# Cross attention in a fused decoder layer: probabilities turned in 32x32 blocks by VectorE, value product on sixteen 32x32 TensorE tiles

## The chip, the cores and the metric

One core of one Trainium2 chip runs one program. The metric is the device time of an execution in microseconds (us). The engines are TensorE (PE in the profile, its weight loads PEld), VectorE (DVE), ScalarE (ACT), GpSimd (POOL) and SyncE (SP), which issues loads. SBUF is the on-chip memory of 128 partitions, PSUM the banks that TensorE writes.

## The reference

A decoder layer on x of 4 x 2048 x 512 floats: causal self attention, cross attention to 154 context rows, a mixture-of-experts FFN, and a layer norm behind each. The change concerns the cross attention, with 16 heads of 32 numbers:

```python
v = (values @ Wv.T).reshape(N, -1, H, D)
k = (keys @ Wk.T).reshape(N, -1, H, D)
q = (query @ Wq.T).reshape(N, Sq, H, D)
scores = jnp.einsum('nqhd,nkhd->nhqk', q, k)
scores = jnp.where(mask == 0, jnp.float32(NEG), scores)
attn = jax.nn.softmax(scores / jnp.sqrt(jnp.float32(D)), axis=-1)
out = jnp.einsum('nhqk,nkhd->nqhd', attn, v).reshape(N, Sq, E)
return out @ Wo.T
```

Everything is fp32. Where a product of 512-long rows is done in a faster format, each operand is split into a high and a low part (`_hi`, `_lo`) and three products are added (`product`, L55 to L57).

## The kernel before, in words

`attention_part` does the self attention (and, at its start, keys and values of the context for all four batches), up to about 1302 us of the run. `post_part` does the rest in 16 groups of 512 queries (four tiles of 128, four groups per batch). It is a software pipeline: while group q makes its queries (stage Q), group a is in cross attention (A), m in output product, layer norm and gate (M), f in the FFN (F). Its loop, `QAMF` in L873, runs 13 times; shorter bodies stand before and behind it.

The order of the work is written by hand in `SCHEDULE` (L664). Each of its eight rows holds one score step; every engine runs the whole list, in its order, and does what of each step is its own. So what stands behind a waiting step on an engine waits too. SP's loads had an order of their own, in its `body`.

A score step n (n = 2c + pair, 0 to 7) covers head group c (four heads) and one pair of query tiles, so eight (tile, head) rows of 154 scores per partition:

- `scores.n`: TensorE multiplies queries and keys on four 32-row tiles (L1073) into the four banks of `p_scores`. There is one such tile, so the next step must wait until VectorE has read it.
- VectorE's `masked_scores` (L1253, `DVE_ANT_0`) adds the mask, writes `post_probs` and takes the maximum, eight times; L1256 makes `post_shift` of it and with that releases `p_scores` and the exponentials.
- `exps.n.0` and `.1`: ScalarE's eight exponentials with their sums (L1173).
- `norm.n`: VectorE's reciprocal of the sums (L1262), then GpSimd multiplies the probabilities by it (L974 twice, and L976 for the 26 end keys into `probs_end`).
- `pT.n.0` to `.2`: TensorE turns the probabilities through the identity (eight products L1083, two of the ends L1087) into the two banks `p_trp`, which the other transposes (x1T, x2T, hT) share; ScalarE copies them to `post_pT` (L1163, L1166).
- `pv.c`, after two steps: four products of 128 keys (L1098) and one of the ends (L1100) into a bank of `p_mmp`, shared with the other products. `oT.c`: ScalarE copies the high part (L1178), VectorE takes the low part (L1267).

Other steps that the prediction names: `xq` and `qe` (queries: product, copy by ScalarE), `wo` (output product), `yv`, `yw`, `ye` (the FFN's products and their copy), `x1T`, `x2T`, `hT` (transposes of the layer's input, of the normed rows and of the hidden rows).

Beside these, VectorE has `ranks` (L1312 to L1329), `weigh` (L1343 to L1353), `moments` (L1297 to L1305), residual and batch norm of the output product (`wa`, L1275 to L1280), of the FFN (`ys`, L1360), and the low parts of the other transposes (L1234). SP loads keys, values, x1 and residuals (L882 to L940).

Of the kernel before, what the change touches and what calls it, by code (L numbers as in the profile page):

```python
# [27 lines left out]
P = 128  # L28
# [4 lines left out]
CREM = CTX - P  # L33
HEADS, DH = 16, 32
# [75 lines left out]
def attention_part(nc, xT, rest, ident, ready, ctx, fold, x_rows, xT_tiles, wqk_d, wvT_d, slope_d, x1_d):  # L110
# [80 lines left out]
    with ExitStack() as scope:  # L191
# [12 lines left out]
        with ExitStack() as early:  # L204
# [131 lines left out]
        def _(pool):  # L336


            pool.memset(ctx_vr[:], 0.0).then_inc(c_preset, 1)
# [27 lines left out]
            pool.dma_start(ctx["vm_d"].rearrange("b p n -> p b n"), ctx_vm[:]).then_inc(c_stored, 16)  # L367
            pool.dma_start(ctx["vr_d"].rearrange("b p n -> p b n"), ctx_vr[:].rearrange("p b c n -> p b (c n)")) \
                .then_inc(c_stored, 16)
# [122 lines left out]
        def _(act):  # L492
            for h in range(C):
                act.wait_ge(fold_full, h + 1)
                act.activation(folded[:, h, :], bank[4 + h][:, 0:GW], ACT.Copy).then_inc(fold_kept, 1)
            for c in range(C):
                for pair in range(2):
                    act.wait_ge(c_k_full, 2 * c + pair + 1)
                    act.activation(ctx_kT[:, 2 * pair:2 * pair + 2, c, :],
# [50 lines left out]
        def _(dve):  # L550
# [10 lines left out]
            dve.tensor_scalar(mask_row[:], mask_in[:], 0, NEG, ALU.is_equal, ALU.mult).then_inc(c_mask_made, 1)  # L561
            dve.wait_ge(c_preset, 1)
            for b in range(B):
                dve.wait_ge(c_v_full, b + 1)

                dve.tensor_copy(ctx_vm[:, b, :], bank[b][:])
                src = bank[4 + b][0:CREM, :].rearrange("p (c r d) -> p c r d", c=C, r=4)
                for r in range(4):
                    last = dve.tensor_copy(ctx_vr[32 * r:32 * r + CREM, b, :, r * DH:(r + 1) * DH], src[:, :, r, :])
                last.then_inc(c_v_kept, 1)  # L570
# [70 lines left out]
def post_part(nc, ident, ready, wg_d, x1_d, kT_d, vm_d, vr_d, mask_d, bg_d, alpha_d, gain_d, shift_d, out_d):  # L641
# [4 lines left out]
    TR = T * P  # L646

# [17 lines left out]
        pT.0.0 pT.0.1 xq.3 norm.1 qe.3 ranks pT.0.2 scores.2 x1T.0 wo.0 gate_exp exps.2.0 wa.0 wo.1 exps.2.1 wa.1 split.0  # L665
        pT.1.0 pT.1.1 wo.2 norm.2 weigh x1T.1 pT.1.2 x2.0 scores.3 x1T.2 wa.2 wo.3 x2.1 exps.3.0 pv.0 wa.3 exps.3.1 oT.0
        pT.2.0 pT.2.1 yv.0 norm.3 hT.0 pT.2.2 x2.2 scores.4 x1T.3 yw.0 ye.0 xq.0 x2.3 exps.4.0 qe.0 exps.4.1 split.1
        pT.3.0 pT.3.1 yv.1 norm.4 ys.0 hT.1 pT.3.2 scores.5 x2T.0 yw.1 ye.1 y.0 pv.1 exps.5.0 exps.5.1 oT.1
        pT.4.0 pT.4.1 yv.2 norm.5 ys.1 hT.2 pT.4.2 scores.6 x2T.1 yw.2 ye.2 y.1 gate.0 exps.6.0 ga.0 exps.6.1
        pT.5.0 pT.5.1 yv.3 norm.6 ys.2 hT.3 pT.5.2 scores.7 x2T.2 yw.3 ye.3 y.2 pv.2 exps.7.0 exps.7.1 oT.2 split.2  # L670
        pT.6.0 pT.6.1 gate.1 norm.7 ys.3 x2T.3 ga.1 pT.6.2 scores.0 xq.1 qe.1 y.3 gate.2 exps.0.0 ga.2 exps.0.1 split.3
        pT.7.0 pT.7.1 gate.3 norm.0 ga.3 pT.7.2 scores.1 tanh xq.2 moments exps.1.0 silu qe.2 pv.3 exps.1.1 oT.3
# [4 lines left out]
            wo.0 wa.0 wo.1 ranks wa.1 gate_exp x2.0 wo.2 wa.2 x2.1 wo.3 wa.3 x2.2 weigh x2.3 yv.0 hT.0 yw.0 ye.0 x2T.0 yv.1 ys.0  # L677
# [52 lines left out]
    with ExitStack() as scope:  # L730
# [149 lines left out]
        def _(sp):  # L880
# [53 lines left out]
            with sp.Fori(0, G - 3) as i:  # L934
                body(i + 1)
# [548 lines left out]
```

## Time and profile before

| | |
|---|---|
| median of 3 runs | 2807.65 us (2803.19 to 2808.95) |
| the profiled execution | 2808.98 us, its span 2807.5 us |
| TensorE busy, share of the span | 2558.5 us, 91% (weight loads 2014.1 us, 72%) |
| VectorE | 1367.5 us, 49% |
| ScalarE | 1199.2 us, 43% |
| GpSimd | 780.9 us, 28% |
| DMA | 133.43 MB, 48 GB/s in the mean |

Busy time is the union of an engine's instructions. A share is a mean over both parts, which have different limits, so the rows below are read stage by stage. The granted clock (PEclk) is the share of full TensorE speed in a stretch. In a timeline the brackets tell how long the engine had been idle, and which instruction's end it waited for.

### The profile page before, as it was taken

How to read it: one execution, taken by the hardware profiler on the slowest of the kernel's cores; microseconds unless marked ns; L12 is line 12 of the kernel's file. 1: busy time of each engine (PE TensorE's matmuls, PEld its weight loads, DVE VectorE, ACT ScalarE, POOL GpSimd, SP SyncE). 2: the span in 40 equal slices, each digit the busy share in tenths (PEclk: the TensorE clock that was granted, in tenths of full speed). 3: DMA queues.
4: the chain of work that ended last, by engine and by line, in shares of the span. 5: the costliest groups of instructions: out<-in, count | busy, mean ns of one | idle time of the engine just before them, and what ended most of it. 6: DMA issues, size and time to landing. Idle time of an engine off the chain costs nothing.

```text
span 2807.5 us, 45866 instructions
## 1 busy us (share of the span) xinstructions
PE 2558.5 (91%) x14248; PEld 2014.1 (72%) x14248; DVE 1367.5 (49%) x4703; ACT 1199.2 (43%) x3491; POOL 780.9 (28%) x1205
## 2 busy tenths in 40 slices
PE   8999999999999999996579899898998999988986
PEld 4778888887888888885356676666666666766665
DVE  1433344333433343333346666666666666666654
ACT  1321232212321232122666566655666666666641
POOL 2110011100110011001234544345444454434542
PEclk9999999999999999998799999999999999999988
DMA  3210021001210111004001111111111111111100
GB/s 138 100 44 31 23 65 57 30 23 44 71 38 23 34 65 42 27 23 134 20 24 48 55 48 46 40 45 55 45 49 31 54 55 44 51 40 45 40 23 30
DMA packets 59860, 133.43 MB, mean 48 GB/s; under 512 B 7586, under 2 KB 10787, under 8 KB 59684
## 3 DMA queue, kind: packets, MB, share of 16 engines
q1 hardware_dynamic: 43172, 77.01, 8.9%
q0 software_dynamic: 16512, 54.38, 5.5%
q8 instruction: 72, 1.18, 0.2%
q14 instruction: 104, 0.85, 0.1%
HBM read 93.78 MB, written 37.59 MB: 47 GB/s over the span
## 4 chain that ended last, share of the span: by engine, by line
PE 22%; DVE 13%; ACT 11%; issue 6%; POOL 1%; DMA 0%; DVEq 0%; SPq 0%; ACTq 0%; POOLq 0%
ACT post_probs L1173 7%; PE p_mmp L55 5%; PE p_mmp L56 5%; PE p_mmp L57 5%; DVE post_probs L1253 4%; PE p_trp L1040 2%; PE p_trp L1083 2%; PE p_scores L1073 2%; DVE post_oT_lo L1267 1%; DVE post_x1T_lo L1234 1%; ACT post_oT_hi L1178 1%; DVE post_hT_lo L1234 1%; DVE post_stats L1360 1%; ACT post_y L1197 1%; PE p_mmp L1100 1%
## 5 line engine op out<-in xcount | busy, mean ns | idle before, releaser
L1173 ACT ACTIVATE post_probs<-post_probs,post_shift 128x154 f32<-128x154 f32 x1024 | 420.2, 415 | 133.5 <-DVE post_shift L1256 121.1
L974 POOL TENSOR_TENSOR post_probs<-post_probs,post_inv_sum 128x512 f32<-128x512 f32 x256 | 261.4, 1040 | 395.9 <-DVE post_inv_sum L1262 395.7
L537 ACT ACTIVATE attn_pT_hi<-a_trp 128x512 fp32r<-128x512 f32 (+3 forms) x160 | 85.1, 533 | 548.9 <-PE a_trp L464 548.9
L1253 DVE CUSTOM_DVE_ANT_0 post_probs<-p_scores,post_mask_row 128x154 f32<-128x154 f32 x1024 | 253.5, 313 | 43.3 <-PE p_scores L1073 37.4
L55 PE MATMUL scores<-attn_xT_hi,attn_qT_lo 128*128 128x512 f32 (+3 forms) x640 | 229.6, 359 | 7.4 <-issue 4.8
L57 PE MATMUL scores<-attn_xT_hi,attn_qT_hi 128*128 128x512 f32 (+3 forms) x640 | 230.0, 359 | 0.0
L56 PE MATMUL scores<-attn_xT_lo,attn_qT_hi 128*128 128x512 f32 (+3 forms) x640 | 229.6, 359 | 0.0
L55 PE MATMUL a_mmp<-attn_v_hi,attn_pT_lo 128*128 128x512 f32 x544 | 222.6, 409 | 1.8 <-DVE attn_pT_lo L604 1.8
L57 PE MATMUL a_mmp<-attn_v_hi,attn_pT_hi 128*128 128x512 f32 x544 | 213.3, 392 | 0.0
L56 PE MATMUL a_mmp<-attn_v_lo,attn_pT_hi 128*128 128x512 f32 x544 | 212.2, 390 | 0.0
L612 DVE CUSTOM_DVE_ANT_0 attn_probs<-scores,attn_alibi 128x512 f32<-128x512 f32 (+3 forms) x160 | 97.9, 612 | 225.1 <-PE scores L57 219.5
L1173 ACT ACTIVATION_READ_ACCUMULATOR post_probs<-post_probs,post_shift 128x1 f32 x1024 | 195.0, 190 | 0.0
L1083 PEld LDWEIGHTS p_trp<-ident,post_probs 128*128 128x128 f32 x1024 | 121.2, 143 | 91.8 <-issue 82.9
L1083 PE MATMUL p_trp<-ident,post_probs 128*128 128x128 f32 x1024 | 139.2, 277 | 49.0 <-DVE post_x1T_lo L1234 45.8
L387 POOL DMA_DIRECT2D x<-attn_res x64 | 37.5, 586 | 470.5 <-DVE attn_res L634 452.1
L604 DVE TENSOR_TENSOR attn_pT_lo<-a_trp,attn_pT_hi 128x512 fp32r<-128x512 f32 (+3 forms) x160 | 97.0, 607 | 127.9 <-ACT attn_pT_hi L537 126.8
L1040 PE MATMUL p_trp<-ident,post_x 128*128 128x128 f32 x512 | 87.5, 298 | 67.9 <-DVE post_x1T_lo L1234 33.3
L382 POOL TENSOR_TENSOR attn_spread<-attn_moments,attn_eps 128x1 f32<-128x1 f32 x64 | 11.9, 187 | 462.0 <-DVE attn_moments L629 462.0
L55 PEld LDWEIGHTS scores<-attn_xT_hi,attn_qT_lo 128*128 128x128 f32 x640 | 120.7, 189 | 25.8 <-issue 8.4
L1163 ACT ACTIVATE post_pT<-p_trp 128x512 f32<-128x512 f32 x256 | 136.4, 586 | 2.4 <-PE p_trp L1083 2.4
L56 PEld LDWEIGHTS scores<-attn_xT_lo,attn_qT_hi 128*128 128x128 f32 x640 | 120.8, 189 | 17.4
L57 PEld LDWEIGHTS scores<-attn_xT_hi,attn_qT_hi 128*128 128x128 f32 x640 | 120.9, 189 | 15.6
(224 smaller groups left out, 6319.1 us busy)
## 6 DMA issues: line engine op xcount, KB each, us to landing
attn_x_in<-xT_tiles_in SPq DMA_DIRECT2D x64, 256.0 KB, 2.7
attn_res<-x_rows_in POOLq DMA_DIRECT2D x64, 256.0 KB, 2.9
x<-attn_res POOLq DMA_DIRECT2D x64, 256.0 KB, 2.4
post_x<-x SPq DMA_DIRECT2D x16, 1024.0 KB, 5.3
post_x_res<-x SPq DMA_DIRECT2D x64, 256.0 KB, 2.6
result<-post_y POOLq DMA_DIRECT2D x64, 256.0 KB, 2.4
post_kT<-ctx_kT SPq DMA_DIRECT2D x16, 308.0 KB, 3.6
post_vm<-ctx_vm SPq DMA_DIRECT2D x16, 256.0 KB, 3.0
```

The costliest lines, as they stand in the source:

```text
L55: pe.matmul(out, ll, rh, start=start, stop=False, skip_group_check=skip)
L56: pe.matmul(out, lh, rl, start=False, stop=False, skip_group_check=skip)
L57: return pe.matmul(out, lh, rh, start=False, stop=stop, skip_group_check=skip)
L537: act.activation(pT[m % 2][0][:, 0:w], trp[bank_of("tr", kind, key)][:, 0:w], ACT.Copy) \
L604: dve.tensor_tensor(pT_lo[:, 0:w], trp[k][:, 0:w], pT_hi[:, 0:w].bitcast(F32), ALU.subtract).then_inc(tr_free[k], 1)
L612: dve.tensor_tensor_reduce(probs[i % 2][:, start:start + w], scores[k][:, 0:w], bias[:, at:at + w], 1.0, CUT, ALU.add, ALU.max, chunk_max[ ...
L974: pool.tensor_tensor(main, main, inverse[:, first:first + 4].broadcast_to([P, 4, P]), ALU.mult).then_inc(probs_ready, 1)
L1040: last = pe.transpose(out[:, c * P:(c + 1) * P], src[:, c * P:(c + 1) * P], ident[:])
L1083: last = pe.transpose(out[:, r * P:(r + 1) * P], probs[at % 2][:, 4 * k + r, 0:P], ident[:])
L1163: act.activation(pT[:, 0:4, t * P:(t + 1) * P], trp[k][:].rearrange("p (r n) -> p r n", r=4), ACT.Copy).then_inc(tr_free[k], 1)
L1173: act.activation(head, head, ACT.Exp, bias=shift[:, at % 2, j:j + 1], scale=float(DH) ** -0.5, accum_out=row_sum[:, at % 2, j:j + 1]).then ...
L1253: dve.tensor_tensor_reduce(probs[n % 2][:, j, :], scores[:, j % 4, at:at + CTX], mask_row[:], 1.0, CUT, ALU.add, ALU.max, row_max[:, j:j + ...
```

## The change

The 154 keys are padded to 160, five blocks of 32 (padded keys are masked to the lowest value). `post_probs` becomes one tile of four steps, each laid out by block, then by tile and head. The new steps are:

- `tp.n`: VectorE takes the reciprocal as before and then transposes the step, 128 x 1280, in place in blocks of 32 x 32. GpSimd spreads the inverse sums to 32 columns each (`inv_wide`, 128 x 256).
- `inv.c`: TensorE turns `inv_wide` (four transposes) into a `p_trp` bank, ScalarE copies it to `inverse`.
- `pv.c`: for five blocks, four partition quarters and four heads a product of 32 x 32 weights with 128 columns, 80 in all, into the unused columns 384 to 511 of the `p_scores` banks. It waits for the next masked scores, and the scores after that wait for `om.c`.
- `om.c`: VectorE multiplies the output by `inverse` into `attended`. `oT.c`: ScalarE copies the high part from there, GpSimd takes the low part.

The transposes of probabilities, their copies and GpSimd's multiplies of the probabilities are gone. The values stand four times in SBUF, once per quarter, by four DMAs; SP's loads get places in `SCHEDULE` (`res`, `keys`, `rows`, `values`). At set-up the zeroing covers the padded keys too, and one copy takes the place of four for the end values.

```diff
     SCHEDULE = """
+        tp.1 xq.3 qe.3 ranks scores.2 values x1T.0 wo.0 gate_exp exps.2.0 wa.0 wo.1 exps.2.1 wa.1 split.0
+        tp.2 wo.2 res.0 weigh x1T.1 x2.0 scores.3 x1T.2 wa.2 wo.3 x2.1 exps.3.0 inv.0 pv.0 wa.3 om.0 exps.3.1 oT.0
+        tp.3 res.1 yv.0 hT.0 x2.2 scores.4 x1T.3 yw.0 ye.0 xq.0 x2.3 exps.4.0 qe.0 exps.4.1 split.1
+        tp.4 res.2 yv.1 ys.0 hT.1 scores.5 x2T.0 yw.1 ye.1 y.0 inv.1 pv.1 exps.5.0 om.1 exps.5.1 oT.1
+        tp.5 res.3 yv.2 ys.1 hT.2 scores.6 x2T.1 yw.2 ye.2 y.1 gate.0 exps.6.0 ga.0 exps.6.1
+        tp.6 yv.3 ys.2 hT.3 scores.7 x2T.2 yw.3 ye.3 y.2 inv.2 pv.2 exps.7.0 om.2 exps.7.1 oT.2 split.2
+        tp.7 keys gate.1 ys.3 x2T.3 ga.1 scores.0 xq.1 qe.1 y.3 gate.2 exps.0.0 ga.2 exps.0.1 split.3
+        tp.0 rows gate.3 ga.3 scores.1 tanh xq.2 moments exps.1.0 silu qe.2 inv.3 pv.3 om.3 exps.1.1 oT.3
...
+                for a in range(4):
+                    sp.dma_start(v[Q * a:Q * a + Q], v_d[bass.ds(b, 1)].rearrange("a (j k) n -> k (a j) n", k=Q)) \
+                      .then_inc(values_in, 16)
...
-                    if what == "norm":
+                    if what == "tp":
                         g = q if t == 0 else a
-                        k = t % 2
                         pool.wait_ge(inv_ready, g * NH + t + 1)
...
+                        pool.tensor_tensor(inv_wide[:, t % 4], sums.unsqueeze(3).broadcast_to(wide),
+                                           ones[:].unsqueeze(2).unsqueeze(3).broadcast_to(wide), ALU.mult) \
+                            .then_inc(inv_spread, 1)
+                    elif what == "oT":
+                        pool.wait_ge(oT_hi_ready, a * C + t + 1)
+                        pool.tensor_tensor(oT[1][:, t, :], attended[:], oT[0][:, t, :].bitcast(F32), ALU.subtract) \
+                            .then_inc(oT_ready, 1)
...
+                        pe.wait_ge(turned, a * NH + 2 * at + 2)
+                        if at < C - 1 or q is None:
+                            pe.wait_ge(s_out, a * NH + min(2 * at + 4, NH))
+                        else:
+                            pe.wait_ge(s_out, q * NH + 2)
+                        pe.sem_inc(passed, 1)
+                        steps = slice(2 * (at % 2), 2 * (at % 2) + 2)
+                        for j in range(BLOCKS):
+                            for quarter in range(4):
+                                rows = slice(Q * quarter, Q * quarter + Q)
+                                for r in range(4):
+                                    h = 4 * at + r
+                                    last = pe.matmul(scores[r * DH:(r + 1) * DH, quarter, OUT:OUT + P],
+                                                     v[rows, j, h * DH:(h + 1) * DH],
+                                                     probs[rows, steps, j, 2 * r:2 * r + 2, :],
+                                                     start=(j == 0), stop=(j == BLOCKS - 1), skip_group_check=True)
+                        last.then_inc(out_full, 1)
...
-                def inverse_sums(n):
+                def turn_blocks(n):
                     g = q if n == 0 else a
                     dve.wait_ge(exp_done, g * (EXPS * NH) + EXPS * (n + 1))
-                    dve.reciprocal(inv_sum[:, n % 2, :], row_sum[:, n % 2, :]).then_inc(inv_ready, 1)
...
+                    dve.reciprocal(inv_sum[:, n % 4, :], row_sum[:, n % 2, :]).then_inc(inv_ready, 1)
+                    step = probs[:, n % 4].rearrange("p b j n -> p (b j n)")
+                    dve.transpose(step, step).then_inc(turned, 1)
...
+                def normalised_output(c):
+                    dve.wait_ge(out_full, a * C + c + 1)
+                    k, n = bank_use("tr", kind, i, "inv", c)
+                    dve.wait_ge(tr_free[k], n + 1)
+                    dve.tensor_tensor(attended[:].rearrange("p (t a s) -> p a t s", t=T, a=4),
+                                      scores[:, :, OUT:OUT + P].rearrange("p a (t s) -> p a t s", t=T),
+                                      inverse[:].rearrange("p (a t s) -> p a t s", t=T, a=4), ALU.mult) \
+                       .then_inc(out_ready, 1)
```

## Rows read from the trace of the kernel before

**Rows 1.** Windows, loop: us, busy PE, PEld, DVE, ACT, POOL, PEclk, DMA share, GB/s.
```profile
1574.00:2627.00 1053.00, 952.84 (x6143) 721.78 (x6142) 664.36 (x2695) 657.33 (x2184) 479.52 (x684) 0.97 0.15 46
```

**Rows 2.** Windows, one group between ends of masked steps, columns as in rows 1.
```profile
2014.77:2031.53 16.76, 13.90 (x83) 9.86 (x81) 10.75 (x41) 7.21 (x24) 5.35 (x5) 1.00 0.10 33
2031.53:2042.75 11.22, 7.01 (x45) 5.75 (x46) 10.54 (x37) 6.85 (x23) 5.67 (x11) 0.91 0.17 47
2042.75:2055.15 12.40, 12.28 (x72) 8.31 (x71) 7.14 (x29) 7.26 (x24) 4.72 (x11) 0.94 0.15 43
2055.15:2066.34 11.19, 10.35 (x68) 8.18 (x72) 4.29 (x24) 7.72 (x25) 3.24 (x5) 1.00 0.00 0
2066.34:2075.73 9.39, 9.11 (x63) 6.45 (x63) 5.35 (x25) 6.79 (x23) 3.88 (x6) 1.00 0.07 28
2075.73:2085.04 9.31, 9.22 (x69) 7.64 (x71) 5.68 (x27) 6.31 (x23) 5.50 (x7) 1.00 0.07 28
2085.04:2095.97 10.93, 10.36 (x73) 7.89 (x73) 6.51 (x29) 6.89 (x23) 5.49 (x7) 1.00 0.48 132
2095.97:2103.56 7.59, 6.94 (x54) 5.90 (x53) 5.14 (x26) 5.67 (x20) 6.17 (x6) 1.00 0.18 70
```

**Rows 3.** Timeline of DVE: start us, us, engine, line, operation, idle before and releaser.
```profile
2019.40 0.69 DVE L1267 TENSOR_TENSOR post_oT_lo<-p_mmp,post_oT_hi 128x512 fp32r<-128x512 f32 x1 [1.36 <-ACT post_oT_hi L1178]
...
2045.77 0.69 DVE L1275 TENSOR_TENSOR post_x<-p_mmp,post_x_res 128x512 f32<-128x512 f32 x1 [0.74 <-PE p_mmp L57]
...
2048.45 0.69 DVE L1267 TENSOR_TENSOR post_oT_lo<-p_mmp,post_oT_hi 128x512 fp32r<-128x512 f32 x1 [0.93 <-ACT post_oT_hi L1178]
...
2052.34 0.43 DVE L1234 TENSOR_TENSOR post_hT_lo<-p_trp,post_hT_hi 128x256 fp32r<-128x256 f32 x1 [2.84 <-ACT post_hT_hi L1147]
...
2063.53 0.42 DVE L1234 TENSOR_TENSOR post_hT_lo<-p_trp,post_hT_hi 128x256 fp32r<-128x256 f32 x1 [0.79 <-ACT post_hT_hi L1147]
...
2071.02 0.69 DVE L1267 TENSOR_TENSOR post_oT_lo<-p_mmp,post_oT_hi 128x512 fp32r<-128x512 f32 x1 [3.61 <-ACT post_oT_hi L1178]
```

**Rows 4.** Groups by line in the loop: busy us, mean ns, idle before.
```profile
L1083 PE MATMUL p_trp<-ident,post_probs 128*128 128x128 f32 x768 | 104.1, 277 | 43.0 <-DVE post_x1T_lo L1234 43.0
...
L1087 PE MATMUL p_trp<-ident,post_probs_end 128*128 128x128 f32 x192 | 37.0, 274 | 7.8 <-ACT post_pT L1163 7.8
...
L1098 PE MATMUL p_mmp<-post_pT,post_vm 128*32 128x512 f32 x384 | 51.1, 605 | 0.0
...
L1100 PE MATMUL p_mmp<-post_pT,post_vr 128*128 128x512 f32 x96 | 54.0, 644 | 0.0
...
L1073 PE MATMUL p_scores<-post_kT,post_qT 32*128 32x154 f32 x1536 | 77.3, 315 | 0.0
...
L1173 ACT ACTIVATE post_probs<-post_probs,post_shift 128x154 f32<-128x154 f32 x768 | 315.2, 415 | 90.9 <-DVE post_shift L1256 80.8 <-ACT post_y L1197 6.6
...
L1253 DVE CUSTOM_DVE_ANT_0 post_probs<-p_scores,post_mask_row 128x154 f32<-128x154 f32 x766 | 189.7, 313 | 15.5 <-PE p_scores L1073 10.3 <-DVE post_rank L1329 3.4
...
L974 POOL TENSOR_TENSOR post_probs<-post_probs,post_inv_sum 128x512 f32<-128x512 f32 x192 | 196.0, 1040 | 252.6 <-DVE post_inv_sum L1262 252.6
...
L1360 DVE BATCH_NORM_STATS2 post_stats<-post_y 128x6 f32<-128x512 f32 x48 | 33.3, 694 | 0.6
...
L1163 ACT ACTIVATE post_pT<-p_trp 128x512 f32<-128x512 f32 x192 | 102.3, 586 | 0.0
```

**Rows 5.** DVE lines 1353 and 1314, loop and end: min/median/max ns.
```profile
L1353 DVE TENSOR_TENSOR post_hid<-post_hid,post_half_w x12: 2005/2007/2009, 1598.4 to 2564.7; 128x1024 f32<-128x1024 f32 x12
...
L1353 DVE TENSOR_TENSOR post_hid<-post_hid,post_half_w x3: 1226/1226/1226, 2649.4 to 2778.4; 128x1024 f32<-128x1024 f32 x3
...
L1314 DVE TENSOR_TENSOR post_both<-post_both,post_gains x12: 1040/1042/1045, 1584.2 to 2550.6; 128x64 f32<-128x64 f32 x12
```

**Rows 6.** Loop branches of PE's queue, lines 873 and 292: min/median/max ns.
```profile
L873 PEldq COMPARE_BRANCH  x13: 76/208/240, 1573.5 to 2627.3; - x13
...
L292 PEldq COMPARE_BRANCH  x3: 83/3342/3575, 386.3 to 996.1; - x3
```

More of the change, by code:

```diff
@@ L566, in _ @@
                 dve.tensor_copy(ctx_vm[:, b, :], bank[b][:])
[L567 to L570, printed above, removed]
+                dve.tensor_copy(ctx_ve[0:CREM, b, :], bank[4 + b][0:CREM, :]).then_inc(c_v_kept, 1)
             dve.wait_ge(c_k_kept, 8)
@@ L646, in post_part @@
     TR = T * P
+    OUT = 512 - P
     KINDS = {"Q": 1, "QAW": 1, "QAM": 1, "QAMF": G - 3, "AMF": 1, "MF": 1, "F": 1}
     SCHEDULE = """
[L665 to L672, printed above, removed]
+        tp.1 xq.3 qe.3 ranks scores.2 values x1T.0 wo.0 gate_exp exps.2.0 wa.0 wo.1 exps.2.1 wa.1 split.0
[6 more added lines that the diff above has]
+        tp.0 rows gate.3 ga.3 scores.1 tanh xq.2 moments exps.1.0 silu qe.2 inv.3 pv.3 om.3 exps.1.1 oT.3
     """
@@ L752, in post_part @@
         qT = sb("qT", [P, C, TR])
-        probs = [sb(f"probs{i}", [P, HALF, CTX]) for i in range(2)]
-        probs_end = [sb(f"probs_end{i}", [P, HALF, 32]) for i in range(2)]
-        pT = sb("pT", [P, 5, TR])
+        probs = sb("probs", [P, 4, BLOCKS, HALF, Q])
+        attended = sb("attended", [P, TR])
+        inv_wide = sb("inv_wide", [P, 4, 2, 4, Q])
+        inverse = sb("inverse", [P, TR])
         oT = split("oT", [P, C, TR])
@@ L932, in _ @@
             load_residual(0, 1)
-            body(0, first=True)
-            with sp.Fori(0, G - 3) as i:
-                body(i + 1)
-            body(G - 2, more=1)
-            body(G - 1, more=0)
-            for t in range(T - 2):
-                sp.wait_ge(mo_a_ready, (G - 1) * T + t + 1)
-                load_residual(G - 1, t + 2)
+            body("Q", 0, None, None, None, 0)
+            body("QAW", 1, 0, None, None, 0)
+            body("QAM", 2, 1, 0, None, 0)
+            with sp.Fori(0, G - 4) as i:
+                body("QAMF", i + 3, i + 2, i + 1, i, i)
+            body("QAMF", G - 1, G - 2, G - 3, G - 4, G - 4, more=False)
+            body("AMF", None, G - 1, G - 2, G - 3, 0)
+            body("MF", None, None, G - 1, G - 2, 0)
         @block.gpsimd
@@ L1076, in body @@
                         last.then_inc(s_full, 1)
-                    elif what == "pT":
-                        k = part[0]
-                        pe.wait_ge(probs_ready, a * (3 * NH) + (3 * at + k + 1))
-                        out = tr_bank(what, at, k)
-                        if k < 2:
-                            for r in range(4):
-                                last = pe.transpose(out[:, r * P:(r + 1) * P], probs[at % 2][:, 4 * k + r, 0:P], ident[:])
-                        else:
-                            ends = probs_end[at % 2][:].rearrange("p j n -> p (j n)")
-                            for t2 in range(2):
-                                last = pe.transpose(out[:, t2 * P:(t2 + 1) * P], ends[:, t2 * P:(t2 + 1) * P], ident[:])
+                    elif what == "inv":
+                        pe.wait_ge(inv_spread, a * NH + 2 * at + 2)
+                        out = tr_bank(what, at)
+                        for t in range(T):
+                            heads = inv_wide[:, (2 * at + t // 2) % 4, t % 2].rearrange("p r n -> p (r n)")
+                            last = pe.transpose(out[:, t * P:(t + 1) * P], heads, ident[:])
                         last.then_inc(tr_full, 1)
@@ L1371, in body @@
                         masked_scores(at)
-                    elif what == "norm":
-                        inverse_sums(at)
+                    elif what == "tp":
+                        turn_blocks(at)
                     elif what == "split":
```

176 lines of the change are left out of this document (79 added, 97 removed), and 6 rows, old and new, of the table STAGE.

## The prediction, made before the changed kernel was run

> **What bounds the kernel now.** The profiled execution took 2808.98 us around a span of 2807.5, the median of the three runs is 2807.65; I count in the span and give the result as a median. First the cross part cut out of the span. Twelve turns of its loop take 1053 us, with TensorE busy 953, VectorE 664, ScalarE 657, GpSimd 480 [rows 1]. By share TensorE seems to bound it, with 9.5% idle.
>
> Second, one group of 512 queries (88.8 us), cut where the eight masked-score steps end [rows 2]. The reader is to see that no interval has the same limit. The second is VectorE's (10.54 of 11.22 busy) and leaves TensorE idle for 4.2 us, and there its granted clock is 0.91. The fifth and sixth are TensorE's by count (9.11 of 9.39, 9.22 of 9.31). But third, the timeline of VectorE [rows 3] shows that it isn't only TensorE: before oT_lo in the fifth interval VectorE waits 3.61 us for ScalarE's copy, which stands behind eight exponentials. Eight exponentials of 0.415 us are 3.3 us, eight masked scores of 0.248 us each (189.7/766) with the shift about 2.2 [rows 4]. So each interval holds a ring, masked scores (VectorE), exponentials (ScalarE), normalisation and what is queued behind it (VectorE), next masked scores, with single score and shift buffers. Ring and TensorE are nearly equal, within some 0.3 us of 9.4. What is taken from TensorE alone buys little; what the change adds to VectorE lies on the ring.
>
> **The change part by part.**
> *TensorE.* Gone per head group: eight transposes and two for the ends for each of two steps, (104.1 + 37.0)/48 = 2.94 us, and the product, (51.1+54.0)/48 = 2.19 us [rows 4]. New: four transposes of inverse sums, 4 x 0.136 = 0.54, and 80 tile products, which fp32 makes 160 records of 128 columns. From below: column tiles four abreast take 51.1/48 = 1.06 us for eight records of 512 columns, 0.13 per 128 columns of the four, and if sixteen tiles run side by side five blocks in two passes take 1.4 us. From above: the score products' 0.050 us a record [rows 4] makes 8 us. I take 1.4, from the column tiles, since the old value product is these tiles with longer columns, while the scores run only four abreast. TensorE then has 4 x (5.13 - 1.94) = 12.8 us less per group by busy time, and is no longer the bound. Up to 3 us pv costs the sum no more: it lies beside the exponentials, and VectorE's om behind it has about 2 us to spare before the reciprocal.
>
> *VectorE.* Added in each of eight steps is a transpose of 1280 elements per partition. The trace has none. Nearest: a 1024-element pass takes 1226 ns undisturbed [rows 5], so about 0.19 + 1.04 ns an element, 1.5 us for 1280. Below: half of that, 0.74, if it takes two elements at a time; above: two passes, 2.8. I take 1.5, the nearest row's, 12 us a group, on the ring, since the output and the next masking stand behind it. The Trainium skill, "VectorE: DVE Perf Modes", section "The three transpose paths", gives 311 ns for 128x128 bf16 in 32x32 blocks; by it an estimate for ten such widths in one instruction lies between 1.4 us, with one start of 0.19, and 3.1, with ten, so a sum of 2760 or of 2960, and no run here shows one. oT_lo (0.69) goes to GpSimd, om takes the same 0.69 earlier, inside the exponentials. Two waits are new: om waits for pv, with the next reciprocal and transpose queued behind it, and scores.4, .6, .0 and .2 wait for om, since the output lies in the scores' banks. With pv under 3 us om is over before the exponentials are, an interval's half ahead of those scores.
>
> *GpSimd.* Two multiplies of 1040 ns and the ends go; one 256-wide spreading comes, about half of 1.04 [rows 4]. VectorE is freed by this: the line L1353 takes 2007 ns in the loop, beside the multiplies, and 1226 at the end, where there are none, and L1314 needs 1042 in the loop for 64 elements [rows 5]. That is 0.8 each; with one more line of the same look in ranks (L1316) and one in weigh (L1351) I take 1.55 us off each of the two stretches. The spreading starts with the transpose and is over before ranks begin. Were the transpose held up as these are, it would cost the 0.5 us of the spreading at each step; batch-norm statistics, with one input, keep 694 ns beside the multiplies [rows 4], so I take nothing for it.
>
> *ScalarE.* Three copies of turned probabilities a step go (586 ns the long ones [rows 4]), one of the inverse comes per head group, of the long ones' size, ahead of the exponentials or between their halves. Values come in four DMAs, not two, ordered ahead of their use by over an interval; SP's waits now follow the plan, and keys, rows and residuals are issued where their buffers come free, as before. Nothing, as long as the interval between issue and use covers them; if not, the wait is one landing a group, part of the rival of late work below.
>
> *The ring, interval by interval* (before in brackets [rows 2]; each gets +1.5 and loses what is named):
> 1 [16.76]: 1.36 wait for oT_hi [rows 3] goes, since pv.3 runs under moments; ranks lose 1.55; -1.4. VectorE's jump at the loop's end stays.
> 2 [11.22]: weigh loses 1.55; 0.
> 3 [12.40]: waits 0.93 for oT_hi and 2.84 for hT_hi [rows 3] go, as TensorE reaches yv and hT about 5 us earlier, and the 0.74 for wo [rows 3]; -3.0.
> 4 [11.19]: exponentials wait for q's copy as before; hT's wait of 0.79 [rows 3] goes, and 0.2 of waiting ahead of q's; +0.5.
> 5 [9.39]: the copy oT_hi (a long copy's size) and oT_lo (0.69 [rows 3]) leave the ring, the inverse's copy takes the place of a pT copy; +0.25.
> 6 [9.31]: two long pT copies ahead of the exponentials (1.17) and the wait for TensorE go; -0.25.
> 7 [10.93]: as 5, TensorE late no more; -0.1.
> 8 [7.59]: TensorE's scores come earlier by the two pT steps ahead of them, of which I count 0.6; +0.9.
> Sum -3.1. New hops between engines (turned, spread, inverse, out) I put at 0.1 us an interval, +0.9: **-2.2 us a group**, x13 = -29; three groups' worth outside the loop, 2.2 each and a little of TensorE's relief, -8. The first part is only touched by set-up on GpSimd, some 2 us more memset before work that waits for DMA: nothing. So -37, 2770.
>
> *Code size.* TensorE's loop branch here takes 208 ns [rows 6]; the same branch in the longer loop of the first part takes 3342 [rows 6]. The new body has 536 more product-and-load pairs (per group 640 + 16 come, 80 + 40 go) on top of 512 (6143/12 [rows 1]). Whether it behaves as the short or the long one no row says; I take the long one. The stall of 3.3 us falls after pv.3, when scores.2 is not due for some 12 us, so it costs nothing on the ring. Exposed, it would be 13 x 3.1 = 41 us, and the result 2807. The Trainium skill, "Runtime: NRT & Kernel Launch", section "Instruction fetch mechanics", says that TensorE's instruction memory holds 2048 instructions and that a taken branch out of it waits for a fetch; the two rows agree, and by it the new body of about 2200 would stall.
>
> **The rivals.**
> *TensorE was the bound and all its relief arrives*, 12.8 us a group: 2807 - 13 x 12.8 or about 2640. For it: 9.1 to 9.2 us busy of 9.3. Against: the ring's own 9.3. Chance 0.05.
> *Nothing in sum.* The hops cost 0.3 more each than I took, or the code stall is exposed: about 2807. Chance 0.09.
> *Slower, the transpose.* Its place: behind the reciprocal in every step, in front of everything else VectorE does. From 1.5 + 2.2/8 = 1.78 us it eats the gain; at two passes (2.8) it adds 1.3 x 8 = 10.4 a group, less 2.2: +8.2 x 15.5, 2934. Held up 0.5 us by the spreading: +1.8 a group, 2835. For it: no row shows a transpose. Against: the 1226 ns. Chance 0.14.
> *Slower, the tile products.* At 8 us TensorE has 4 x (8.54 - 5.13) = 13.6 us more a group, is the bound at 79.2 + 13.6 = 93 us busy, with 3 us of waits 96: +7.2 x 15.5, about 2920. For it: 0.050 us a record in the scores. Against: the column tiles. And between, TensorE waiting more at a lower granted clock (0.91 where it is now idle [rows 2]) or late with hT and wo behind pv: about 2830. Together 0.14.
> *The ring as summed.* Chance 0.58, its own range 2735 to 2800.
>
> **How the numbers follow.** The time is the ring's, 2770. Its range takes in hops of 0 to 0.3 us (-10 to +21 us), a transpose 0.2 off either way (20), half of the third interval's gain (20). The range for 8 in 10 reaches down to 2712, which takes in a transpose at 1.2 us and part of TensorE's relief, and up to 2850, which holds no change, the held-up transpose and the late TensorE, and leaves out two passes, the issue-bound product and the full relief. About 0.2%, 5.6 us, is what a measurement of this kernel can tell from no change. Faster: 0.58 + 0.05, 0.63; same 0.09; slower 0.14 + 0.14, 0.28.
>
> **What would show it.** Right: the transpose at 1.4 to 1.6 us; intervals between shifts of 15.4, 11.2, 9.4, 11.7, 9.6, 9.1, 10.8 and 8.5 and a little for hops; L1353's successor near 1226 ns; VectorE busy near 64 us a group (55.4 + 12 - 3.1) and TensorE near 66, TensorE waiting for VectorE in most rows. pv under 3 us from first to last record. Wrong: a transpose over 1.78 us; VectorE waiting for TensorE's output product; TensorE busy over 90% still; a granted clock in the loop below 0.95; keys or values landing after the score or product that needs them; a stall of TensorE's branch that a VectorE wait follows.

## The result and the profile after

The changed kernel takes 2914.57 us in the median (2906.45 to 2928.93, 4 runs), the kernel before 2808.3 beside it: a ratio of 1.0386, 95% interval 1.0342 to 1.0430. It is 106 us slower where 2770 had been forecast.

The page of the changed kernel, its busy line and its instruction queues (columns: packets, MB, share of 16 engines), and below it the same queue on the page of the kernel before:

```profile
PE 2539.4 (87%) x22824; PEld 2048.2 (71%) x22824; DVE 1480.8 (51%) x4819; ACT 1078.9 (37%) x3171; POOL 607.4 (21%) x1014
...
q8 instruction: 209, 3.42, 0.5%
```

```profile
q8 instruction: 72, 1.18, 0.2%
```

TensorE is busy for less time than before (2539 us, 2558.5 before) with 8,576 more product records (each product of pv is two). What grew is what is brought in to be executed: 209 packets of 16 KB (3.42/209 MB) on queue 8, not 72. Between 1600 and 2600 us, inside the loop, they are 104, and none in the kernel before.

The same windows as [rows 2], one group cut where the eight masked steps end, in the changed kernel:

```profile
1962.47:1980.32 17.85, 10.97 (x201) 8.37 (x202) 10.37 (x42) 6.43 (x22) 4.42 (x3) 0.81 0.34 78
1980.32:1992.94 12.62, 11.55 (x69) 9.07 (x67) 10.54 (x37) 6.01 (x20) 2.81 (x9) 1.00 0.14 42
1992.94:2003.47 10.53, 8.96 (x202) 6.88 (x202) 8.47 (x30) 6.45 (x22) 4.05 (x10) 1.00 0.19 54
2003.47:2014.77 11.30, 9.60 (x58) 7.56 (x58) 5.43 (x25) 6.54 (x22) 1.35 (x3) 1.00 0.00 0
2014.77:2025.29 10.52, 9.36 (x208) 7.37 (x207) 6.64 (x27) 6.18 (x22) 3.21 (x5) 1.00 0.08 28
2025.29:2034.38 9.09, 8.09 (x57) 6.58 (x55) 6.82 (x28) 5.13 (x20) 3.65 (x5) 1.00 0.08 29
2034.38:2047.79 13.41, 11.16 (x214) 9.38 (x213) 7.77 (x30) 6.16 (x21) 4.85 (x6) 0.87 0.37 104
2047.79:2056.03 8.24, 6.91 (x51) 5.73 (x49) 6.02 (x28) 4.48 (x17) 4.56 (x4) 1.00 0.20 76
```

Intervals 4, 6 and 8 are within 0.4 us of the forecast (11.7, 9.1, 8.5). The excess lies in 1, 3, 5 and 7, the four that hold a value product (about 200 products each), and in 2, right behind 1. What waits there is told by TensorE's and VectorE's waits in 1600 to 2700 us (line waited for, releaser: us in total, times, longest):

```profile
PE p_scores L1108 <- issue: 73.2, 46, 2.5
PE p_mmp L58 <- issue: 51.0, 23, 4.0
...
DVE post_attended L1279 <- PE p_scores L1108: 108.1, 41, 4.3
```

TensorE stops in the middle of each pv and behind the loop's branch with no releaser, and VectorE waits for pv. TensorE's timeline from pv.2 to the next turn (start, us, line, count, idle before) shows both:

```profile
2034.55 1.99 PE L1108 MATMUL p_scores<-post_probs,post_v 32*32 32x128 f32 x136
2038.79 0.71 PE L1108 MATMUL p_scores<-post_probs,post_v 32*32 32x128 f32 x24 [2.25 <-issue]
...
2056.18 1.86 PE L1108 MATMUL p_scores<-post_probs,post_v 32*32 32x128 f32 x124 [1.48 <-DVE post_shift L1265]
2059.61 1.24 PE L1108 MATMUL p_scores<-post_probs,post_v 32*32 32x128 f32 x36 [1.58 <-issue]
2064.23 0.79 PE L58 MATMUL p_mmp<-post_x1T_hi,post_wq_lo 128*128 128x512 f32 x1 [3.37 <-issue]
2064.82 0.63 PE L59 MATMUL p_mmp<-post_x1T_lo,post_wq_hi 128*128 128x512 f32 x1
2065.24 0.63 PE L60 MATMUL p_mmp<-post_x1T_hi,post_wq_hi 128*128 128x512 f32 x1
```

After 136 records pv.2 stands still for 2.25 us, pv.3 after 124 for 1.58, and the query product behind the branch starts 3.37 us late and then runs at a record each 0.43 us: the granted clock is 0.50 there (2064.23 to 2069.09 us), the 1.2 GHz level; at 1.00 (2051.30 to 2054.00 us) a record takes 0.23 us. Behind the pause in pv.2 it is 0.50 too (2040 to 2042 us), so a pause costs its own length and slower products after it. In turn after turn the stops come after the same records: 158 in pv.0, 146 in pv.1, 136 in pv.2, 124 in pv.3. These came out as priced in the forecast: the loop's branch on TensorE, the transpose, and L1314's and L1353's successors, freed of the multiplies [rows 5, 6] (min/median/max ns):

```profile
L879 PEldq COMPARE_BRANCH  x13: 79/3637/3911, 1586.5 to 2731.3; - x13
```

```profile
L1273 DVE STREAM_TRANSPOSE post_probs<-post_probs x128: 1457/1460/1465, 1331.7 to 2794.4; 128x1280 f32<-128x1280 f32 x128
```

```profile
L1326 DVE TENSOR_TENSOR post_both<-post_both,post_gains x11: 224/225/227, 1687.2 to 2637.8; 128x64 f32<-128x64 f32 x11
...
L1365 DVE TENSOR_TENSOR post_hid<-post_hid,post_half_w x12: 1224/1226/1228, 1608.2 to 2654.7; 128x1024 f32<-128x1024 f32 x12
```

### The profile page after: what moved, and what is told of

Read it like the earlier page. It is cut to its first block, busy times and chain, and to the rows that moved or that the text cites. A ratio compares the mean times of both kernels' runs of the same rounds, so it can differ in the third digit from the quotient of the medians.

```text
span 2905.0 us, 61711 instructions
## 1 busy us (share of the span) xinstructions
PE 2539.4 (87%) x22824; PEld 2048.2 (71%) x22824; DVE 1480.8 (51%) x4819; ACT 1078.9 (37%) x3171; POOL 607.4 (21%) x1014
## 3 DMA queue, kind: packets, MB, share of 16 engines
q1 hardware_dynamic: 49828, 89.84, 10.9%
q8 instruction: 209, 3.42, 0.5%
## 4 chain that ended last, share of the span: by engine, by line
PE 26%; DVE 11%; issue 11%; ACT 6%; POOL 1%; DMA 0%; DVEq 0%; SPq 0%; ACTq 0%; POOLq 0%
PE p_mmp L58 6%; PE p_scores L1108 6%; PE p_mmp L59 5%; PE p_mmp L60 5%; ACT post_probs L1179 5%; DVE post_probs L1262 3%; PE p_scores L1082 2%; PE p_trp L1046 2%; DVE post_probs L1273 2%; DVE post_stats L1372 1%; PE p_trp L1091 1%; PE p_mmp L1144 1%; DVE post_hT_lo L1240 1%; DVE post_stats L1289 1%; DVE post_x L1287 1%
## 5 line engine op out<-in xcount | busy, mean ns | idle before, releaser
L1179 ACT ACTIVATE post_probs<-post_probs,post_shift 128x160 f32<-128x160 f32 x1024 | 424.6, 420 | 142.9 <-DVE post_shift L1265 137.1
L1108 PE MATMUL p_scores<-post_probs,post_v 32*32 32x128 f32 x10240 | 178.6, 298 | 153.7 <-issue 115.4
L1262 DVE CUSTOM_DVE_ANT_0 post_probs<-p_scores,post_mask_row 128x160 f32<-128x160 f32 x1024 | 259.9, 320 | 20.9 <-PE p_scores L1082 17.9
L1108 PEld LDWEIGHTS p_scores<-post_probs,post_v 32*32 32x32 f32 x10240 | 133.8, 107 | 190.9 <-issue 182.2
L1273 DVE STREAM_TRANSPOSE post_probs<-post_probs 128x1280 f32<-128x1280 f32 x128 | 186.9, 1460 | 0.0
L58 PE MATMUL p_mmp<-post_x1T_hi,post_wq_lo 128*128 128x512 f32 x256 | 122.9, 480 | 61.1 <-issue 55.5
L1082 PE MATMUL p_scores<-post_kT,post_qT 32*128 32x160 f32 x2048 | 117.9, 338 | 21.6 <-DVE post_shift L1265 10.9
L977 POOL TENSOR_TENSOR post_inv_wide<-post_inv_sum,post_ones 128x256 f32<-128x256 f32 x128 | 78.9, 616 | 230.3 <-DVE post_inv_sum L1271 229.3
```

What stands on the lines that cost most here:

```text
L58: pe.matmul(out, ll, rh, start=start, stop=False, skip_group_check=skip)
L977: pool.tensor_tensor(inv_wide[:, t % 4], sums.unsqueeze(3).broadcast_to(wide), ones[:].unsqueeze(2).unsqueeze(3).broadcast_to(wide), ALU.m ...
L1082: last = pe.matmul(scores[:, r, t2 * KEYS:(t2 + 1) * KEYS], qT[rows, c, t * P:(t + 1) * P], kT[rows, c, :], start=True, stop=True, skip_gr ...
L1108: last = pe.matmul(scores[r * DH:(r + 1) * DH, quarter, OUT:OUT + P], v[rows, j, h * DH:(h + 1) * DH], probs[rows, steps, j, 2 * r:2 * r + ...
L1179: act.activation(head, head, ACT.Exp, bias=shift[:, at % 2, j:j + 1], scale=float(DH) ** -0.5, accum_out=row_sum[:, at % 2, j:j + 1]).then ...
L1262: dve.tensor_tensor_reduce(probs[:, n % 4, :, 2 * r + t2, :], kept, masks, 1.0, CUT, ALU.add, ALU.max, row_max[:, j:j + 1]).then_inc(s_kep ...
```

## The experiments

Below, "group" is the mean of nine groups in the loop, from one end of scores.1 to the next: 87.9 us before, 95.2 changed. Each run's ratio is to the kernel before on the same chip. A pause in a pv is a stretch of over 0.3 us between two of its records in which TensorE does nothing.

**Is it instruction supply?** TensorE's loop written out; a shorter value product; and, on the kernel before, short products that add nothing but instructions.

```diff
+            if engine is nc.tensor:
+                for i in range(G - 3):
+                    body("QAMF", i + 3, i + 2, i + 1, i, i)
+            else:
                 with engine.Fori(0, G - 3) as i:
```

> Changed kernel with TensorE's loop alone written out 13 times, so that its queue has no branch; everything else as it is. Theory F (instruction supply: TensorE's body of 1048 product-and-load pairs is brought in anew each turn, which costs 3.6 us at the branch, slow query products behind it, and 1.2 to 2.3 us inside each pv): the branch goes, the pauses inside pv stay at about 1.6 us each, instruction packets stay near 209, 3 to 6 us a turn less, 2835 to 2875 us. Theory R (the ring through VectorE is longer by its transposes and hops, TensorE's pauses lie under waits that are there anyway): within 10 us of 2914.

Measured 2825.45 us, ratio 1.0049 (1.0028 to 1.0070), 89 us less than the changed kernel and 10 less than theory F allows. The branch is gone, and of the 52 pv in the loop groups 16 still pause, in runs of three or four and one at the end, where 51 of 52 did; theory F had all of them stay. The place of the pause moves on from group to group, since a group isn't a whole number of 256 instructions.

```diff
-                        for j in range(BLOCKS):
+                        for j in range(BLOCKS - 1):
```

> Changed kernel with four of the five key blocks in the value product (keys 128 to 153 are left out of it): 128 records a pv, 920 pairs a turn, everything else as it is. Theory F: the body is short enough to stay in place, so instruction packets fall to about 72 to 80, the branch to about 0.2 us, no pause inside pv: 6 to 9 us a turn less, 2795 to 2830 us. Theory R, or a theory W by which the tile products' own time is the cost: at most a fifth of pv's 2.3 us of records, 0.45 us four times a turn: 2890 to 2914.

2812.43 us, ratio 1.0011 (0.9996 to 1.0025). The time is theory F's, its reason isn't: 205 packets still come in, the branch takes 4.8 us, but no pv pauses. So the body does not stay in place at 920 pairs, and a pv of 128 pairs, 256 instructions, runs through where one of 320 stops (a later run shows that one of 256 can stop too).

```diff
+                        for j in range(17):
+                            for r in range(4):
+                                h = 4 * at + r
+                                pe.matmul(out[r * DH:(r + 1) * DH, 0:4], vm[:, h * DH:(h + 1) * DH], pT[:, r, 0:4],
+                                          start=True, stop=True, skip_group_check=True)
```

> Kernel before with 136 short extra product records (4 columns, same weights, overwritten by the products behind them) ahead of each pv: 1056 pairs a turn, as many as the changed kernel. Theory F: TensorE's branch takes 3.4 us or more, instruction packets rise above 190, waits with no releaser come up among the short products or behind them; 4 us a turn or more beyond what the run with 96 extra records scales to. Theory W: TensorE's extra time is that of the short records alone, 17/12 of what the run with 96 adds, branch 0.2 us.

> Kernel before with 96 short extra product records ahead of each pv: 896 pairs a turn, some 1900 instructions. Theory F: the body stays in place, branch 0.2 us, packets about 72, and the time rises by the records alone, 0 to 5 us a turn (2808 to 2875). Theory W: the same here; the two part in the run with 136.

2862.62 us (ratio 1.0188, 1.0167 to 1.0209) and, with range(12), 2853.32 (1.0146, 1.0124 to 1.0168). Both bring in some 200 packets (209, 192) and have the long branch (4.4 and 3.5 us), so here too the limit that I had set was wrong: somewhere between 512 pairs and 896 a body stops staying in place. And the branch alone costs the kernel before little, as VectorE's own branch stops the same interval: the step from 96 to 136 records adds 9 us, less in proportion than the first 96 (43); their own time (43.2 and 57.9 us busy in eleven turns) covers both. So bringing a loop in anew isn't dear by itself here. Theory F falls in that form; what remains is where the pauses lie.

**Is it the place?** Theory P: instructions come in blocks of 256 (16 KB), the next asked for when one is entered; only a stretch that runs through a second edge faster than a block arrives must wait. (That the next is asked for at that moment is a guess of the theory.) The loop is left as it is and everything in it moved.

```diff
+            if engine is nc.tensor:
+                for _ in range(150):
+                    engine.sem_inc(passed, 1)
             with engine.Fori(0, G - 3) as i:
```

> Changed kernel with 150 one-instruction semaphore increments on TensorE's queue ahead of the loop, so that every place in the loop body moves by 150 instructions; the loop itself is the same. Theory P (instructions arrive in blocks of 16 KB, the next asked for when one is entered; pv's 320 instructions run in 2.3 us and now meet a second block's edge at their records 158, 146, 136 and 124, where they wait; with the shift the second edge lies behind pv among slow products): pv 2.3 us without a pause in the loop, the branch's 3.6 us stays, 2910 goes to 2830 to 2860. Theory S (the supply is too slow for 2160 instructions a turn wherever the edges lie): the pauses move to other places, over 2895.

> The same with 256 increments, one whole block of 64-byte instructions. Theory P: the edges meet the same records as in the changed kernel (158, 146, 136, 124), 2905 to 2930. Theory S, or a cause that lies in the group ahead of the loop: as the run with 150.

With 150: 2820.29 us, ratio 1.0042 (1.0027 to 1.0057), 94 us less than the changed kernel, by nothing but 150 instructions that do no work, and 10 us below the range of theory P. With 256: 2939.38 us, ratio 1.0447 (1.0430 to 1.0464), 9 us above its range. The same pv, first with 150, then with 256, in TensorE's timeline:

```profile
1971.50 2.31 PE L1111 MATMUL p_scores<-post_probs,post_v 32*32 32x128 f32 x160 [1.53 <-DVE post_shift L1268]
```

```profile
2032.01 2.29 PE L1111 MATMUL p_scores<-post_probs,post_v 32*32 32x128 f32 x158 [1.53 <-DVE post_shift L1268]
2035.48 0.40 PE L1111 MATMUL p_scores<-post_probs,post_v 32*32 32x128 f32 x2 [1.18 <-issue]
```

All 160 records in 2.31 us, or a stop after the 158th, as in the changed kernel; with 256 the other three stop after 146, 136 and 124 again. A cause ahead of the loop, or a supply that is too slow wherever the edges lie, would not come back after exactly one block. (The increments themselves cost some 17 us, once, in the group in which they stand: 104.1 us, 87.5 in the changed kernel; 256 cost 41, 128.3 us. Without them the run with 150 would lie below the kernel before at some 2803, and the one with 256 at some 2899.) Its eight intervals are, in the mean, 16.35, 11.31, 9.32, 11.28, 9.52, 9.13, 10.86 and 8.74 us.

**What do the branches cost?** VectorE waits with no releaser behind its branch (27.0 us in eleven turns) and once more within ranks (L1336, 26.6 us in eleven turns). In the kernel before it waits behind its branch alone (line waited for, releaser: us, times, longest, 1600 to 2600 us):

```profile
DVE post_inv_sum L1262 <- issue: 37.3, 11, 4.0
```

> Changed kernel with the loops of TensorE and of VectorE written out. VectorE waits 25 us for instructions behind its branch and 26 us within ranks in some 10 turns of the changed kernel. If both are the branch's, VectorE's waits with no releaser fall from 5 to under 1.5 us a turn, and the time by 2 to 4 us a turn against TensorE alone written out (2825): 2775 to 2805. If TensorE sets that interval by itself: 2815 to 2835.

> Changed kernel with TensorE's loop kept and shifted by 150 instructions, VectorE's loop written out. Against the shift alone (2820), VectorE's 5 us a turn of waiting for instructions go, but TensorE's branch (3.6 us, with products at 1.2 GHz behind it) holds scores.2 in the same interval: 2800 to 2820. If VectorE held it, 2765 to 2795.

> Kernel before with the loops of TensorE and of VectorE written out, to tell what the same edit is worth without the change. VectorE's wait for instructions behind its branch (37 us in 11 turns) goes; TensorE had none inside its loop. VectorE's jump lies in the longest interval of the group, where TensorE is idle for 2.9 of 16.8 us, so 1 to 3 us a turn: 2770 to 2800. If then TensorE is what holds it, 2800 to 2811.

The loop edit above, with `engine in (nc.tensor, nc.vector)`: 2783.01 us, ratio 0.9893 (0.9877 to 0.9910), in spite of pauses in 19 of 52 pv; both of VectorE's waits are gone. TensorE's loop kept and shifted, VectorE's written out: 2803.2, ratio 0.9976 (0.9957 to 0.9995), interval 1 at 14.6 us and 2 at 12.6; where TensorE's branch is gone too and no pv pauses they are 12.8 and 11.3 (the fastest run below). So without VectorE's branch TensorE's costs 3.1 us a group. With VectorE's branch in place it costs nothing: in the run with TensorE's loop alone written out, interval 1 takes 16.6 us in the six of nine groups whose pv.3 does not pause, 16.35 in the run with 150, which keeps the branch. The kernel before with both written out: 2778.47, ratio 0.9898 (0.9868 to 0.9928), interval 1 from 16.6 to 13.5. So the loops' branches were worth 30 us in the kernel before, with no change to the attention at all. The two were not written out one by one there, but VectorE's wait of 37.3 us is gone and TensorE's branch had taken 208 ns [rows 6].

**With supply out of the way.** Both loops written out, and in the 13 loop groups 44 short products, so that a group comes to nearly a whole number of blocks and the edges stay where they do no harm.

```diff
                         out = mm_bank(what, at)
+                        if at == 0 and kind == "QAMF":
+                            for r in range(44):
+                                pe.matmul(out[0:32, 0:4], ident[:, 0:32], ident[:, 0:4], start=True, stop=True,
+                                          skip_group_check=True)
```

> Changed kernel with both loops written out and 44 short products (88 records, of constants, into a bank that the output product then overwrites) ahead of wo.0 in the 13 loop groups, so that a group has 258 instructions modulo 256 more than a whole number of blocks and the second block's edge stays behind pv. Theory P: no pause inside pv in the 13 groups (some 26 of 46 had one of 1.6 us in the run without the short products, 2783): 10 to 45 us less, 2740 to 2775. Theory S: the short products cost 0.5 to 1 us a turn and pauses stay: 2783 to 2800.

> The same, with SP's loop written out as well and keys, mask and values loaded only where a new batch begins (every fourth group). scores.0 waits up to 2.2 us for the keys in the runs without pauses; if that wait is on the ring, 0.5 to 1.6 us a turn less than the run above, 5 to 20 us; if the scores are waited for by nothing then, the same within 5 us.

2766.86 us, ratio 0.9854 (0.9826 to 0.9883), and no pause in any of the 52 pv (19 and not 26 before; the larger number took in waits ahead of pv.3, which end 0.1 us behind VectorE's shift and so are the ring's). With fewer loads (`keys` and `values` only where the group's number is a multiple of four) 2773.5 (0.9876, 0.9847 to 0.9905), a miss: the wait for the keys is not on the ring, and why the second interval grew by 1 us (13.6, 12.6 without) stays open. The 88 short records cost 2.97 us a group (29.7 us busy in ten), since all went to one column tile.

```diff
-                                pe.matmul(out[0:32, 0:4], ident[:, 0:32], ident[:, 0:4], start=True, stop=True,
+                                cols = slice(32 * (r % 4), 32 * (r % 4) + 32)
+                                pe.matmul(out[cols, 0:4], ident[:, cols], ident[:, 0:4], start=True, stop=True,
```

> The run with both loops written out and 44 short products, these now in four column tiles in turn. Theory P: the 88 records take 0.7 to 1.0 us and not 2.95, wo is earlier by that, and the second interval falls from 12.6 to 11.2 to 11.6 us: 2745 to 2757. If the second interval's growth was a pause for instructions: unchanged, 2762 to 2770.

2742.05 us, ratio 0.9760 (0.9743 to 0.9778), the fastest of the runs that leave nothing out: 0.92 us for the short records (10.1 us in eleven groups), and the second interval at 11.3. The short records in one column tile, and below in four (count, busy us, mean ns, idle before):

```profile
L1123 PE MATMUL p_mmp<-ident 128*32 128x4 f32 x880 | 29.7, 173 | 0.0
```

```profile
L1124 PE MATMUL p_mmp<-ident 128*32 128x4 f32 x968 | 10.1, 175 | 0.0
```

A group of the faster one, in the windows of [rows 2]:

```profile
1989.02:2001.82 12.80, 12.70 (x303) 10.32 (x304) 10.82 (x42) 6.42 (x22) 4.38 (x3) 1.00 0.46 105
2001.82:2012.85 11.03, 8.83 (x55) 6.37 (x53) 10.35 (x37) 6.00 (x20) 2.81 (x9) 1.00 0.16 49
2012.85:2021.97 9.12, 8.60 (x202) 6.76 (x202) 8.30 (x29) 6.44 (x22) 3.99 (x10) 1.00 0.21 60
2021.97:2033.18 11.21, 9.57 (x58) 7.55 (x58) 5.36 (x25) 6.54 (x22) 1.35 (x3) 1.00 0.01 1
2033.18:2042.66 9.48, 9.23 (x208) 7.30 (x206) 6.51 (x27) 5.99 (x22) 3.23 (x5) 1.00 0.09 31
2042.66:2051.75 9.09, 8.14 (x57) 6.62 (x55) 6.75 (x28) 5.17 (x20) 3.65 (x5) 1.00 0.08 29
2051.75:2062.47 10.72, 9.86 (x216) 8.43 (x215) 7.67 (x30) 5.97 (x21) 4.88 (x6) 1.00 0.45 147
2062.47:2070.85 8.38, 6.62 (x49) 5.44 (x47) 6.05 (x28) 4.47 (x17) 4.56 (x4) 1.00 0.14 54
```

The granted clock is 1.00 in all eight (0.81 and 0.87 above in intervals 1 and 7). Two steps of the forecast can be tested on this kernel: without the transposes, and with four key blocks in pv, edits as above and `dve.sem_inc(turned, 1)` in place of the transpose. The first was also made on the changed kernel.

> Changed kernel without the transposes (the probabilities stay unturned, the value product runs over them as they lie; the reciprocal and all waits stay). Theory R (the ring through VectorE sets the pace): eight times 1.46 us a group less, 11 us a group, 2914 to 2740 to 2780. Theory F or P (TensorE's instruction supply sets it): the ring has slack at the steps where VectorE waits for pv, so only the steps without pv gain, 0 to 5 us a group: 2840 to 2910.

> The same without the transposes (the value product runs over unturned probabilities, all waits stay). Ring theory: 1.1 to 1.46 us less in each of the eight intervals where the ring holds, 9 to 11.7 us a group, 115 to 165 us less than the run above: 2585 to 2640. If TensorE is the bound once its supply is smooth: at most 3 us a group, 2700 or more.

> The same as the first of these, with four of five key blocks in the value product (keys 128 to 153 are left out of it; 256 instructions a turn less, so the edges of blocks stay where they are). If pv at 2.3 us lies beside the exponentials, as forecast for up to 3 us: within 6 us of the first run. If its records are on the ring: 0.4 us in four intervals, 20 to 27 us less.

Without transposes 2830.19 us on the changed kernel (ratio 1.0085, 1.0068 to 1.0102; all 52 pv pause) and 2644.43 on the aligned one (0.9397, 0.9378 to 0.9415), 98 us less than with them: between the two theories. A group of the latter:

```profile
1941.49:1953.76 12.27, 12.20 (x302) 9.89 (x302) 10.29 (x40) 6.42 (x22) 4.38 (x3) 1.00 0.49 110
1953.76:1963.98 10.22, 9.12 (x57) 6.88 (x55) 9.54 (x36) 6.01 (x20) 2.80 (x9) 1.00 0.20 53
1963.98:1973.11 9.13, 8.60 (x202) 6.76 (x202) 6.93 (x29) 6.45 (x22) 3.99 (x10) 1.00 0.22 60
1973.11:1983.15 10.04, 9.35 (x58) 7.54 (x58) 4.16 (x23) 6.58 (x22) 1.35 (x3) 1.00 0.01 2
1983.15:1992.12 8.97, 8.97 (x207) 7.33 (x206) 5.46 (x26) 6.01 (x22) 3.18 (x5) 1.00 0.10 33
1992.12:1999.98 7.86, 7.86 (x57) 6.54 (x55) 5.55 (x27) 5.18 (x20) 3.65 (x5) 1.00 0.09 33
1999.98:2009.41 9.43, 8.54 (x207) 7.17 (x206) 6.40 (x29) 5.33 (x20) 4.81 (x6) 1.00 0.39 109
2009.41:2017.51 8.10, 7.90 (x57) 6.72 (x55) 4.84 (x27) 5.06 (x18) 4.53 (x4) 1.00 0.32 123
```

In the means of nine groups, intervals 4, 6 and 7 give back 1.1 to 1.3 of the transpose's 1.46 us, interval 2 1.05, 1, 5 and 8 0.4 to 0.5, and interval 3 nothing: there TensorE runs without a gap from pv.0 on, with the transpose and without. In 5 and 6 TensorE is now busy without a gap (8.97 of 8.97, 7.86 of 7.86), and stands 0.5 and 1.2 us behind the ring: that is all that a cheaper transpose could bring in those.

With four blocks 2760.42 us (0.9815, 0.9790 to 0.9841), 18 us more than with five, against both expectations: the edges, nearly fixed from group to group, move by 64 instructions with each pv within one, and pv.2 pauses in 12 of 13 groups (21.7 us in all). Here are two groups that follow each other:

```profile
1643.44 1.85 PE L1112 MATMUL p_scores<-post_probs,post_v 32*32 32x128 f32 x122
1646.87 0.41 PE L1112 MATMUL p_scores<-post_probs,post_v 32*32 32x128 f32 x6 [1.58 <-issue]
...
1726.14 1.84 PE L1112 MATMUL p_scores<-post_probs,post_v 32*32 32x128 f32 x121
1729.73 0.42 PE L1112 MATMUL p_scores<-post_probs,post_v 32*32 32x128 f32 x7 [1.76 <-issue]
```

From the first group to the last the stop walks from record 123 to 111, one record, two instructions, a group. That is what a group has over a whole number of blocks of 256 instructions, so these stops too are at the edges, and here in a pv of 256 instructions. The interval of pv.2, 7, grows by 0.8 us in the mean, as interval 3 does by 0.6, where no pause shows within pv.0. In 1 and 5, where no pause fell, the fifth block's 0.4 us show nothing: 12.79 and 9.48 us, with five 12.80 and 9.48. There pv's last block is hidden.

## Why the prediction was wrong, step by step

*The step that failed* is "Code size". It took the new body for one that is brought in anew, rightly, and the branch at 3.3 us, rightly (3.64), but placed the whole price at the branch, behind pv.3, where it "costs nothing on the ring". That is true of the branch, as long as VectorE's own branch stops the same interval. The price lies in pv itself, whose 320 instructions run faster than the next block comes; the forecast put the supply inside pv at nothing. In the nine groups, changed kernel against the run with 150: 2.2 us in interval 1, 0.7 in 2, 2.0, 2.2 and 2.0 in 3, 5 and 7, and -0.4 in 8: 8.7 us a group, x13 = 113 of the 144 us between 2770 and 2914. The pauses themselves are some 6.4 us of the 8.7, an estimate (four of 73.2/46 us); the rest is what follows them, slower products at the 0.50 clock among it. The forecast's own sign of being wrong, a granted clock below 0.95 in the loop, came up: 0.92 from 1600 to 2700 us. The rival that came nearest, TensorE late "with hT and wo behind pv", had the place and 2830, at a lower chance and without the cause.

The Trainium skill, "Runtime: NRT & Kernel Launch", section "Instruction fetch mechanics", tells of 16 KiB blocks, with which the packets agree, of a crossing that is mostly hidden, which held for the long products and not for pv, and of 2048 instructions for TensorE, from which I took that a shorter body stays; the body of 896 pairs, some 1900 instructions, did not. Its wait of a taken branch is told of a target outside the current two blocks, which the prediction put as outside the 2048. Neither is the limit here, since 512 pairs, four blocks at least, stay in place.

*The ring's sum held.* Forecast with hops 15.5, 11.3, 9.5, 11.8, 9.7, 9.2, 10.9 and 8.6 us; the run with 150 has 16.35, 11.31, 9.32, 11.28, 9.52, 9.13, 10.86 and 8.74. Seven of eight are within some 0.5 us. Interval 1 is 0.85 over: VectorE's second pause, within ranks, had not been seen. That the two sums are equal, 86.5, is in part luck, since interval 4 is 0.5 under. And the base was too long: the group of [rows 2] takes 88.8 us, the mean group 87.9 (interval 3 has 12.40 in the one, 11.7 in the mean), so that the loop gained 1.4 us a group and not 2.2.

*The 33 us that are left* between 2770 and the run with 150 without its increments, some 2803: by the spans of the two traces, the 13 loop groups are 13 us shorter than before without the increments, where 29 had been forecast, and what lies outside the loop is 7 us longer, where 8 less had been forecast. What makes the outside longer was not tested.

*The transpose* is 1460 ns (1.5 taken, 0.74 to 2.8 bounded), undisturbed by the spreading beside it (1457 to 1465, over 128). By the Trainium skill, "VectorE: DVE Perf Modes", section "The three transpose paths", the estimate had been 1.4 with one start, and the trace agrees (1.46 us). On the ring it is with 0.4 to 1.3 us in seven of eight intervals, not with 1.5 in each; in 1, 3, 5 and 6 TensorE comes next.

*VectorE freed from GpSimd*: 225 and 1226 ns in the loop, as taken. *pv*: 2.31 us without a pause, 1.4 taken, and its last block hidden where it could be seen. *TensorE's relief* was put at 12.8 us a group by busy time; it is some 5 to 6 (79.6 us before, 74.7 with 150, 74.1 with 0.9 of short records in the fastest run). *The hops* of 0.1 us were not measured by themselves; om's wait for pv, with the reciprocal and the transpose queued behind it, was named, and is how a pause in pv reaches the ring (108 us of VectorE's waits).

*The rivals.* The transpose in two passes and pv at 8 us did not come. TensorE as the bound of every interval did not either: at 76.6 us busy of 93.6 (the sum of the windows above) its time is not what ends the changed kernel's group, its supply is. With supply out of the way it bounds intervals 1 (12.70 of 12.80 busy) and 3.

## What to carry to other kernels

Count instructions, not only columns, where many short products stand in a row: a stretch of some 256 instructions or more in 2 us, as here, can stop TensorE for 1 to 3 us, and whether it does hangs on where in the program it lies, so an edit far ahead of it can change the time by 3%. A wait with no releaser that comes after the same record in every turn, and a larger packet count on the instruction queue, are the sign; shift the code, write the loop out, or make the group a whole number of blocks. Compare a change with a kernel before that has the same cure: here 2742 against 2778, 1.3% for the attention, the rest for the loops (the 44 short products, which the kernel before did not get, are on the side of the change).

## What was not expected of the hardware

150 instructions that do nothing took 94 us off; 256 gave nothing but their own cost, and added 25. Writing VectorE's and TensorE's loops out took 30 us off a kernel whose TensorE was busy 91% of the time. 88 product records of four columns took 2.97 us in one column tile and 0.92 in four. How far ahead the blocks are asked for is inferred from the place of the pauses, and at which length a loop stays in place, between 512 and 896 pairs, was not tried more closely.
